# First loads over two queues, and Wo's lo parts in eight pieces on VectorE, in a gated cross-attention block

## The chip, the cores and the metric

The kernel runs on one core of one Trainium2 chip. The metric is the device time of one launch in microseconds; lower is better. Five engines of the core work side by side and meet by semaphores: TensorE (PE, with its weight loads PEld), VectorE (DVE), ScalarE (ACT), GpSimd (POOL) and SyncE (SP). In this kernel SP issues nearly all transfers; ACT issues a few small ones.

## The reference

One block of a gated cross-attention model in fp32: 8 batches, 256 tokens, 1024 features, 32 query heads over 8 key/value heads of 32 features.

```python
def reference(x, ctx_4096, g_xattn, g_ffn, ...):
    # cross-attention of the normalised x over the context
    q = layernorm(x) @ Wq + bq                  # (8, 256, 1024)
    k, v = ctx @ Wk + bk, ctx @ Wv + bv         # (8, 256, 256) each
    w = softmax(q k^T / sqrt(32))               # 4 query heads share one key/value head
    x = x + tanh(g_xattn) * ((w v) @ Wo + bo)
    # feed-forward: one base matrix, and a LoRA mixture of 2 out of 8 experts of rank 16
    h = layernorm(x)
    gates = softmax(top_2(h @ gate_w.T))
    y = h @ base_w.T + base_b + 2.0 * sum_e gates[e] * (h @ A[e].T) @ B[e].T
    return x + tanh(g_ffn) * y
```

## The kernel before

Every matrix product in full precision is made from three products of rounded numbers. An operand is split into a hi part (a copy that rounds, on ACT) and a lo part (raw minus hi, on VectorE or GpSimd); the products hi x hi, hi x lo and lo x hi are added up in PSUM. For the weights Wq and Wo, which share one place in SBUF (`W1`), the lo part overwrites the raw one. Activations and weights both take this way.

Phase A goes over the batches (0, a loop over 1 to 6, and 7 as the last), and in each over eight steps, one for each key/value head. Step s of a batch holds on TensorE: the scores of the next head (`scores`, four fills of the banks sc0 and sc1), half a projection, the rest of the scores, the product with V of the head before (`pv`), the transposed scores of this head with the maximum already in them (`scores_t`), the transpose of the next head's maxima (`maxima_t`) and more of a projection. VectorE's step is: four maxima (`score_max`, L1194), `maxima` (a cast and a subtraction of 8 elements a partition, L1206 and L1208), the division of the output of the head before (`y_out`, L1214 and L1218), then what else falls into the step, and the lo part of a Q projection (`q_lo`, L1162). GpSimd adds the two key chunks of the exponentials (L545), twice in a step. ACT makes the exponentials (L980) and the hi parts. Q and K go through HBM (`q_scratch`, `k_scratch`) and come back stacked (`Qstack`, `Kstack`) for a product over 96 rows, hi and lo parts above one another; `queries_out`, `queries_in`, `keys_out` and `keys_in` on SP do that.

The order of every engine is written out by hand; an engine runs its list strictly in order and each wait holds up all that is behind it. The transfers of one issuer go through one queue.

The start (before the batches): SP loads x, the first quarter of Wq, the context, Wk, then five small biases and gates, Wq 1, Wv, Wq 2 and Wq 3. TensorE makes the first two Q projections (`first_q`) with all hi products ahead of the lo ones, `first_k` in the same manner, then the projections 2 and 3 with `q_proj`, which takes the three products for each k in turn and so needs the lo part of Wq 1 first; then two K pieces, and the scores of head 0. GpSimd makes both halves of the lo part of Wq 0 (L570), then those of Wv (L573) and Wq 3 (L550).

The last batch has no next batch to prepare. Wo is loaded into W1 by quarters of 256 columns (`load_wo`) as soon as the Wq columns in the same place are used; ACT makes the hi parts at the steps 1, 2, 4 and 5 (`WO_STEPS`), and the lo parts are made at the same steps by VectorE (quarters 0 and 2) and GpSimd (quarters 1 and 3). From step 4 on the place of the projections is taken by the first output projection, token chunk 0 of batch 0 (`o_half`, banks pj0 and pj1): the first half of 512 columns in the steps 4 and 5, the second in 6 and 7, each with its hi weights ahead of its lo ones, in four parts of six matmuls. `y_lo` splits the attention outputs at steps 2 and 5.

Phase B follows: output projection, residual, second normalisation, and feed-forward for 16 chunks of 128 tokens. Its first chunk needs the base weights, split by VectorE (`wb_lo`, L1222) between the steps of the first residual, and GpSimd's split of the LoRA B weights (L606).

## Time and profile before

| | |
|---|---|
| time, median of 3 runs | 1001.27 us (999.84 to 1002.18) |
| time of the profiled execution | 1002.87 us |
| its span | 1001.1 us |
| mean granted clock of TensorE | 0.99 |
| TensorE busy | 970.3 us |
| VectorE busy | 665.4 us |
| ScalarE busy | 305.5 us |
| GpSimd busy | 257.1 us |

How to read it: the span is the time from the first to the last instruction of one profiled execution. A busy engine is one with an instruction running; where TensorE is not busy it waits for another engine or a transfer. Phase A ends at about 581 us; the last batch begins at about 513 us. The granted clock is what the chip gave TensorE in a stretch, as a share of 2.4 GHz; it takes the values 1 and 0.5.

### The profile page before, as it was taken

How to read it: one execution, taken by the hardware profiler on the slowest of the kernel's cores; microseconds unless marked ns; L12 is line 12 of the kernel's file. 1: busy time of each engine (PE TensorE's matmuls, PEld its weight loads, DVE VectorE, ACT ScalarE, POOL GpSimd, SP SyncE). 2: the span in 40 equal slices, each digit the busy share in tenths (PEclk: the TensorE clock that was granted, in tenths of full speed). 3: DMA queues.
4: the chain of work that ended last, by engine and by line, in shares of the span. 5: the costliest groups of instructions: out<-in, count | busy, mean ns of one | idle time of the engine just before them, and what ended most of it. 6: DMA issues, size and time to landing. Idle time of an engine off the chain costs nothing.

```text
span 1001.1 us, 19532 instructions
## 1 busy us (share of the span) xinstructions
PE 970.3 (97%) x7056; PEld 849.4 (85%) x7056; DVE 665.4 (66%) x1196; ACT 305.5 (31%) x563; POOL 257.1 (26%) x237
## 2 busy tenths in 40 slices
PE   7899999999999999999997899999999999999997
PEld 6888888888888888888885578999999999999997
DVE  6497787887977878879778887445445555444543
ACT  5254453443543534435444361110111111001100
POOL 4353443433534435335334440000000000000000
PEclk9899999999999999999998899999999999999999
DMA  9743553635545436354475551111111111111111
GB/s 304 219 151 120 169 164 108 195 95 160 167 121 176 151 106 195 95 170 157 121 218 163 179 213 64 64 64 63 63 52 51 45 62 50 55 63 63 63 43 43
DMA packets 97408, 120.70 MB, mean 121 GB/s; under 512 B 9312, under 2 KB 80096, under 8 KB 96864
## 3 DMA queue, kind: packets, MB, share of 16 engines
q1 hardware_dynamic: 95328, 119.74, 37.5%
q10 hardware_dynamic: 2048, 0.53, 0.2%
q8 instruction: 21, 0.34, 0.1%
q14 instruction: 11, 0.09, 0.0%
HBM read 81.96 MB, written 37.75 MB: 120 GB/s over the span
## 4 chain that ended last, share of the span: by engine, by line
PE 78%; DVE 14%; issue 3%; DMA 2%; SPq 1%; POOL 1%; ACT 0%; DVEq 0%; POOLq 0%
PE sc L781 16%; PE pj L668 13%; PE pj L898 13%; PE kvb L898 6%; PE sc L719 5%; PE pvb L750 5%; PE kvb L638 5%; PE tb L737 4%; DVE negmax L1194 3%; DVE rsum L1214 3%; DVE mx L1206 2%; PE kvb L634 2%; PE pvb L754 2%; PE pj L934 2%; PE tb L883 1%
## 5 line engine op out<-in xcount | busy, mean ns | idle before, releaser
L545 POOL TENSOR_TENSOR psum_k<-probT 128x512 f32<-128x512 f32 x128 | 166.0, 1299 | 306.9 <-ACT probT L980 306.9
L1194 DVE TENSOR_REDUCE negmax<-sc 128x2 f32<-128x512 f32 x256 | 164.6, 685 | 83.1 <-PE sc L719 82.8
L668 PE MATMUL pj<-xnT,W_hi 128*128 128x256 f32 x992 | 189.1, 289 | 2.2 <-DVE W_lo L1222 2.2
L668 PEld LDWEIGHTS pj<-xnT,W_hi 128*128 128x128 f32 x992 | 154.0, 191 | 23.2 <-issue 19.8
L980 ACT ACTIVATE probT<-tb 128x512 f32<-128x512 f32 x256 | 137.5, 587 | 64.5 <-PE tb L737 64.3
L781 PE MATMUL sc<-W_hi,yhl 128*128 128x512 f32 x480 | 154.6, 398 | 0.0
L668 PE MATMUL pj<-xnT,W_lo 128*128 128x256 f32 x496 | 140.0, 282 | 0.0
L898 PE MATMUL pj<-Wb_hi,x2T 128*128 128x386 f32 x512 | 134.0, 342 | 0.0
L1214 DVE RECIPROCAL rsum<-pvb 128x256 f32<-128x256 f32 x64 | 111.9, 1748 | 6.3 <-PE pvb L754 6.3
L781 PEld LDWEIGHTS sc<-W_hi,yhl 128*128 128x128 f32 x480 | 90.0, 188 | 21.7 <-issue 0.4
L719 PE MATMUL sc<-Kstack,Qstack 96*128 96x256 f32 x512 | 91.4, 293 | 8.2 <-DVE negmax L1194 3.6
L598 POOL TENSOR_TENSOR veps<-mv,eps 128x1 f32<-128x1 f32 x16 | 5.3, 331 | 360.0 <-DVE mv L1326 360.0
L668 PEld LDWEIGHTS pj<-xnT,W_lo 128*128 128x128 f32 x496 | 94.9, 191 | 0.0
L781 PE MATMUL sc<-W_lo,yhl 128*128 128x512 f32 x240 | 94.8, 395 | 0.0
L719 PEld LDWEIGHTS sc<-Kstack,Qstack 96*128 96x128 f32 x512 | 76.3, 191 | 21.8 <-DVE negmax L1194 12.2
L898 PEld LDWEIGHTS pj<-Wb_hi,x2T 128*128 128x128 f32 x512 | 93.3, 188 | 0.5
L971 ACT ACTIVATE Qhl<-pj,bq_sb 128x256 fp32r<-128x256 f32 x64 | 30.4, 475 | 186.9 <-PE pj L668 185.2
L737 PE MATMUL tb<-Qstack,Kstack 98*128 98x512 f32 x256 | 87.0, 421 | 0.0
L898 PE MATMUL pj<-Wb_lo,x2T 128*128 128x386 f32 x256 | 84.2, 338 | 0.0
L898 PE MATMUL kvb<-Wb_hi,x2T 128*128 128x388 f32 x256 | 67.8, 340 | 1.9 <-DVE x2T L1345 1.6
L750 PE MATMUL pvb<-probT,V 128*32 128x256 f32 x1024 | 69.0, 387 | 0.0
L1248 DVE TENSOR_TENSOR x<-x,bias 128x1024 f32<-128x1024 f32 x16 | 20.2, 1265 | 63.9 <-DMA x<-x 63.9
(143 smaller groups left out, 1541.8 us busy)
## 6 DMA issues: line engine op xcount, KB each, us to landing
Qstack<-q_scratch SPq DMA_DIRECT2D x192, 128.0 KB, 2.6
q_scratch<-Qhl SPq DMA_DIRECT2D x64, 256.0 KB, 2.2
xb<-x SPq DMA_DIRECT2D x16, 512.0 KB, 5.9
ctxb_raw<-ctxT SPq DMA_DIRECT2D x16, 512.0 KB, 5.3
yT_scratch<-y_sb SPq DMA_DIRECT2D x64, 128.0 KB, 1.8
yraw<-yT_scratch SPq DMA_DIRECT2D x16, 512.0 KB, 4.7
x<-x SPq DMA_DIRECT2D x16, 512.0 KB, 3.4
out<-x SPq DMA_DIRECT2D x16, 512.0 KB, 2.6
```

The source lines that it names most:

```text
L545: nc.gpsimd.tensor_tensor(psum_k[:, g, :], probT[:, s % 2, 0, g, :], probT[:, s % 2, 1, g, :], ALU.add).then_inc(pk_ok, 1)
L638: last = nc.tensor.matmul(kvb[:, c * KV:(c + 1) * KV], ctxb[x_][:, k, c * P:(c + 1) * P], Wkv[w][:, k, KV:2 * KV], **flags)
L668: last = nc.tensor.matmul(pj[m % 2][:, 0:T], W1[w][:, k, m * P:(m + 1) * P], xnT[:, h, k, :], start=k == 0 and w == HI and h == HI, stop=k ...
L719: last = nc.tensor.matmul(sc[f % 2][:, i * T:(i + 1) * T], Qstack[0:ROWS, s % AHEAD, 2 * pair + i, qc * P:(qc + 1) * P], Kstack[0:ROWS, s, ...
L737: nc.tensor.matmul(tb[f % 2][:], Kstack[0:ROWS_M, s, kc * P:(kc + 1) * P], Qstack[0:ROWS_M, s % AHEAD, 2 * pair:2 * pair + 2, :].rearrange ...
L750: nc.tensor.matmul(pvb[DH * g:DH * (g + 1), 0:T], V[:, kc, s * DH:(s + 1) * DH], probT[:, s % 2, kc, g, :], start=kc == 0, stop=kc == TC - 1)
L781: last = nc.tensor.matmul(banks[h][:], yhl[:, c, y_, k, :], W1[w][:, k, h * 512:(h + 1) * 512], start=k == 0 and y_ == HI and w == HI, sto ...
L898: last = nc.tensor.matmul(f_bank[g][:, 0:F_AT[g + 1] - F_AT[g]], x2T[:, a, k, :], Wb[w][:, k, F_AT[g]:F_AT[g + 1]], start=k == 0 and (a, w ...
L971: nc.scalar.activation(Qhl[:, m % AHEAD, HI, :], pj[m % 2][:, 0:T], ACT.Identity, bias=bq_sb[:, m:m + 1]).then_inc(qhi_ok, 1)
L980: nc.scalar.activation(probT[:, s % 2, kc, 2 * pair:2 * pair + 2, :].rearrange("p g t -> p (g t)"), tb[f % 2][:], ACT.Exp, scale=SCALE).th ...
L1194: nc.vector.tensor_reduce(negmax[:, s % 2, qc, 2 * pair:2 * pair + 2], sc[f % 2][:].rearrange("p (g k) -> p g k", g=2), axis=AX.X, op=ALU.max,
L1214: nc.vector.reciprocal(rsum[:], pvb[:, T:2 * T]).then_inc(rs_ok, 1)
```

## The change

It has four parts.

- Start, transfers: the five bias and gate loads are issued by ACT ahead of its first work, and Wq 2 and Wq 3 by ACT after its hi part of Wq 1; SP's list loses them. `keys_in(0, 0)` comes ahead of `queries_in(0, 1)` on SP, `queries_out(0, 3)` ahead of `keys_out(0, 1)`.
- Start, arithmetic: VectorE makes the lo part of the first half of Wq 0 (GpSimd still makes the second). The projections 2 and 3 (`second_q`) take all products with hi weights of both first, then those with lo weights. ACT's and VectorE's lists are put into an order that fits.
- Last batch: the lo parts of Wo are made by VectorE alone, in eight pieces of 2 x 512 elements a partition (`wo_lo`), at the steps given by `WO_ROWS`; `y_lo(0, 0)` goes from step 2 to step 3. `first_o` takes the hi weights of the first half, two lo matmuls of it, the hi weights of the second half, and then the other lo ones, in eight slots of six matmuls. `load_wo(0)` stands ahead of the Q and K loads of step 0.
- First feed-forward chunk: GpSimd's split of the LoRA B weights waits until VectorE's last base split is done.

```diff
+        WO_ROWS = {0: (), 1: (), 2: (0, 1), 3: (2,), 4: (3,), 5: (), 6: (4,), 7: (5, 6, 7)}
+        YLO_STEPS = (3, 5)
...
 # SP, start
             load_wkv(0)
-            for dst, src in ((bq_sb[:], bq), (bk_sb[:], bk), ...):
-                sp.dma_start(dst, src).then_inc(c_ld, DMA)
             load_w1(wq, 1, wq_ld)
             load_wkv(1)
-            for i in range(2, N_W1):
-                load_w1(wq, i, wq_ld)
...
             keys_out(0, 0)
+            keys_in(0, 0)
             queries_in(0, 1)
-            keys_in(0, 0)
             queries_out(0, 2)
+            queries_out(0, 3)
             keys_out(0, 1)
-            queries_out(0, 3)
...
 # SP, batch
+                    if last and s == 0:
+                        load_wo(0)
                     if not (first and s == 0) and s <= XT_STEP:
                         sp.wait_ge(st_full, E_FILLS * unit(b, s))
...
 # GpSimd
-            for m in range(2):
-                cols = slice(m * P, (m + 1) * P)
-                pool.wait_ge(wqhi_ok[0], m + 1)
-                nc.gpsimd.tensor_tensor(W1[LO][:, :, cols], ...).then_inc(wqlo_ok[0], 1)
+            pool.wait_ge(wqhi_ok[0], 2)
+            nc.gpsimd.tensor_tensor(W1[LO][:, :, P:2 * P], ...).then_inc(wqlo_1b, 1)
...
-                    if last and s in (WO_STEPS[1], WO_STEPS[3]):
-                        i = WO_STEPS.index(s)
-                        pool.wait_ge(wohi_ok, i + 1)
-                        nc.gpsimd.tensor_tensor(w1_columns(W1[LO], i), ...).then_inc(wolo_ok[i // 2], 1)
...
             pool.wait_ge(wbhi_ok[WB_LB], 1)
+            pool.wait_ge(wblo_ok[WB_LB - 1], 1)
             nc.gpsimd.tensor_tensor(Wlb[LO][:], Wlb[RAW][:], ...).then_inc(wblo_ok[WB_LB], 1)
...
 # TensorE
+            def second_q():
+                pe.wait_ge(wqhi_ok[1], 1)
+                for m in range(2, AHEAD):
+                    pe.wait_ge(pj_free, pj_q(0, m) - 1)
+                    for k in range(KC):
+                        for h in (HI, LO):
+                            nc.tensor.matmul(pj[m % 2][:, 0:T], W1[HI][:, k, m * P:(m + 1) * P], xnT[:, h, k, :], ...)
+                pe.wait_ge(wqlo_ok[1], 1)
+                for m in range(2, AHEAD):
+                    for k in range(KC):
+                        last = nc.tensor.matmul(pj[m % 2][:, 0:T], W1[LO][:, k, m * P:(m + 1) * P], xnT[:, HI, k, :], ...)
+                    last.then_inc(pj_full, 1)
...
+            def first_o(slot):
+                with_hi = [[(h, k, y_, HI) for k in range(KC) for y_ in (HI, LO)] for h in range(2)]
+                with_lo = [[(h, k, HI, LO) for k in range(KC)] for h in range(2)]
+                order = with_hi[0] + with_lo[0][:2] + with_hi[1] + with_lo[0][2:] + with_lo[1]
+                for h, k, y_, w in order[6 * slot:6 * slot + 6]:
+                    if k == 0 and (y_, w) == (HI, HI):
+                        if h == 0:
+                            pe.wait_ge(ylo_ok, 1)
+                            pe.wait_ge(pj_free, PJ * B)
+                        pe.wait_ge(wohi_ok, (h + 1) * N_W1 // 2)
+                    if w == LO and k % 2 == 0:
+                        pe.wait_ge(wolo_ok, 4 * h + k // 2 + 1)
+                    last = nc.tensor.matmul(pj[h][:], yhl[:, 0, y_, k, :], W1[w][:, k, h * 512:(h + 1) * 512], ...)
...
             first_k()
-            for m in range(2, AHEAD):
-                q_proj(0, m, 0)
-                q_proj(0, m, 1)
+            second_q()
...
 # ACT, start
+            for dst, src in ((bq_sb[:], bq), (bk_sb[:], bk), ...):
+                act.dma_start(dst, src).then_inc(c_ld, DMA)
             x_apply(0, 0)
...
             q_hi(0, 0)
+            q_hi(0, 1)
             w1_hi(wq_ld, 1, wqhi_ok[1])
-            q_hi(0, 1)
+            for i in range(2, N_W1):
+                act.dma_start(w1_columns(W1[RAW], i), w1_columns(wq, i)).then_inc(wq_ld[i], DMA)
+            k_hi(0, 0)
             wkv_hi(1)
-            k_hi(0, 0)
+            q_hi(0, 2)
+            q_hi(0, 3)
             w1_hi(wq_ld, 2, wqhi_ok[2])
-            q_hi(0, 2)
+            k_hi(0, 1)
             w1_hi(wq_ld, 3, wqhi_ok[3])
-            q_hi(0, 3)
-            k_hi(0, 1)
...
 # VectorE
+            def wo_lo(n):
+                h, k = n // 4, n % 4 * 2
+                to_lo(wohi_ok, (h + 1) * N_W1 // 2, [w[:, k:k + 2, h * 512:(h + 1) * 512] for w in W1], wolo_ok)
...
+            to_lo(wqhi_ok[0], 1, [w[:, :, 0:P] for w in W1], wqlo_ok[0])
             for h in range(2):
                 ctx_lo(0, h)
+            dve.wait_ge(c_ld, 5 * DMA)
+            q_lo(0, 0)
             wkv_lo(0)
-            dve.wait_ge(c_ld, 5 * DMA)
-            for m in range(2):
-                q_lo(0, m)
+            q_lo(0, 1)
             w1_lo(wqhi_ok[1], 1, 1, wqlo_ok[1])
...
+                    if last and s == NKV - 1:
+                        for n in WO_ROWS[s]:
+                            wo_lo(n)
                     if u1:
                         y_out(*u1)
...
-                    if last and s in (WO_STEPS[0], WO_STEPS[2]):
-                        i = WO_STEPS.index(s)
-                        w1_lo(wohi_ok, i + 1, i, wolo_ok[i // 2])
-                    if last and s in Y_STEPS:
-                        y_lo(0, Y_STEPS.index(s))
+                    if last and s < NKV - 1:
+                        for n in WO_ROWS[s]:
+                            wo_lo(n)
+                    if last and s in YLO_STEPS:
+                        y_lo(0, YLO_STEPS.index(s))
```

## Rows read from the trace of the kernel before

**Rows 1.** The page: busy time by engine; transfers (instruction xcount, KB each, us to landing).
```profile
PE 970.3 (97%) x7056; PEld 849.4 (85%) x7056; DVE 665.4 (66%) x1196; ACT 305.5 (31%) x563; POOL 257.1 (26%) x237
...
q_scratch<-Qhl SPq DMA_DIRECT2D x64, 256.0 KB, 2.2
```

**Rows 2.** TensorE's waits, 0 to 62 us: total us, times, longest us.
```profile
PE sc L719 <- DMA Kstack<-k_scratch: 2.7, 1, 2.7
PE pj L668 <- DVE W_lo L1222: 2.2, 1, 2.2
```

**Rows 3.** The chain that ended last, 0 to 50 us: start us, us, what.
```profile
22.22 8.26 DMA q_scratch<-Qhl
...
35.42 2.72 DMA Kstack<-k_scratch
...
43.96 1.43 PE kvb L638 x12
```

**Rows 4.** Timelines of the start: start us, us, engine, line, operation; idle before, releaser.
```profile
4.47 5.07 SPq L342 DMA_DIRECT2D bq_sb<-bq  x1
...
19.52 2.28 DVE L1222 TENSOR_TENSOR Wkv_lo<-Wkv_raw,Wkv_hi 128x2048 fp32r<-128x2048 f32 x1
...
20.18 1.92 ACT L1011 ACTIVATE W_hi<-W_raw 128x2048 fp32r<-128x2048 f32 x1 [1.22 <-DMA W_raw<-wq]
...
23.19 1.91 ACT L1011 ACTIVATE Wkv_hi<-Wkv_raw 128x2048 fp32r<-128x2048 f32 x1 [0.74 <-DMA Wkv_raw<-wkv]
...
32.25 5.25 POOL L550 TENSOR_TENSOR W_lo<-W_raw,W_hi 128x2048 fp32r<-128x2048 f32 x1 [2.48 <-ACT W_hi L1011]
```

**Rows 5.** Busy time in stretches; after the engines granted clock, DMA share, GB/s.
```profile
27.00:28.00 1.00, 1.00 (x7) 1.00 (x6) 0.00 (x0) 1.00 (x1) 1.00 (x1) 0.50 1.07 378
...
526.00:532.00 6.00, 4.23 (x42) 2.75 (x41) 5.57 (x9) 4.07 (x6) 1.63 (x1) 1.00 0.54 170
...
545.00:546.00 1.00, 1.00 (x4) 0.86 (x4) 0.00 (x0) 0.50 (x2) 0.00 (x0) 0.50 0.86 266
```

**Rows 6.** TensorE's waits, 500 to 640 us.
```profile
PE sc L727 <- DVE mx L1208: 6.7, 2, 3.4
PE sc L719 <- DVE negmax L1194: 3.6, 3, 1.7
PE kvb L898 <- DVE Wb_lo L1222: 1.9, 1, 1.9
```

**Rows 7.** Timelines of the last batch and of what follows it.
```profile
518.67 2.67 DVE L1194 TENSOR_REDUCE negmax<-sc 128x2 f32<-128x512 f32 x4
...
527.45 2.56 DVE L1194 TENSOR_REDUCE negmax<-sc 128x2 f32<-128x512 f32 x4
...
536.63 4.53 POOL L589 TENSOR_TENSOR W_lo<-W_raw,W_hi 128x2048 fp32r<-128x2048 f32 x1
...
537.75 3.44 DVE L1206 CAST mx<-negmax 128x8 fp32r<-128x8 f32 x1
...
564.48 2.57 DVE L1194 TENSOR_REDUCE negmax<-sc 128x2 f32<-128x512 f32 x4
...
575.25 1.13 PE L781 MATMUL pj<-W_hi,yhl 128*128 128x512 f32 x4
...
580.65 0.39 PE L781 MATMUL sc<-W_hi,yhl 128*128 128x512 f32 x1
...
596.47 7.13 DVE L1222 TENSOR_TENSOR Wb_lo<-Wb_raw,Wb_hi 128x2320 fp32r<-128x2320 f32 x2
```

**Rows 8.** Line 1222, VectorE's splits, 500 to 620 us: ns min/median/max, first and last start.
```profile
L1222 DVE TENSOR_TENSOR Wb_lo<-Wb_raw,Wb_hi x4: 2522/2689/4649, 585.2 to 601.0; 128x2320 fp32r<-128x2320 f32 x4
L1222 DVE TENSOR_TENSOR yhl<-yraw,yhl x3: 1216/1853/2179, 533.0 to 611.0; 128x1024 fp32r<-128x1024 f32 x3
L1222 DVE TENSOR_TENSOR W_lo<-W_raw,W_hi x2: 2912/2916/2921, 524.2 to 553.2; 128x2048 fp32r<-128x2048 f32 x2
```

**Rows 9.** Tile ctxb_lo, 0 to 45 us: its splits on VectorE.
```profile
L1222 DVE TENSOR_TENSOR ctxb_lo<-ctxb_raw,ctxb_hi x2: 1640/2522/3404, 14.6 to 16.2; 128x1024 fp32r<-128x1024 f32 x2
```

More of the change, by code:

```diff
@@ L684, in first_q @@
                 for m in range(2):
-                    pe.wait_ge(wqlo_ok[0], m + 1)
+                    pe.wait_ge((wqlo_ok[0], wqlo_1b)[m], 1)
                     for k in range(KC):
                         last = nc.tensor.matmul(pj[m][:, 0:T], W1[LO][:, k, m * P:(m + 1) * P], xnT[:, HI, k, :],
+                                                start=False, stop=k == KC - 1)
+                    last.then_inc(pj_full, 1)
[5 more added lines that the diff above has]
+                        for h in (HI, LO):
+                            nc.tensor.matmul(pj[m % 2][:, 0:T], W1[HI][:, k, m * P:(m + 1) * P], xnT[:, h, k, :],
+                                             start=k == 0 and h == HI, stop=False)
+                pe.wait_ge(wqlo_ok[1], 1)
+                for m in range(2, AHEAD):
+                    for k in range(KC):
+                        last = nc.tensor.matmul(pj[m % 2][:, 0:T], W1[LO][:, k, m * P:(m + 1) * P], xnT[:, HI, k, :],
                                                 start=False, stop=k == KC - 1)
@@ L756, in pv, with o_half @@
                 last.then_inc(pv_full, 1)
-            def o_half(b, c, h, banks, parts=(0, 1, 2, 3)):
+            def o_half(b, c, h):
                 n = TC * b + c
-                if 0 in parts:
-                    pe.wait_ge(ylo_ok, n + 1)
-                    if isinstance(b, int) and b == 0:
-                        if c == 0:
-                            pe.wait_ge(pj_free, PJ * B)
-                            pe.wait_ge(wohi_ok, (h + 1) * N_W1 // 2)
-                        else:
-                            pe.wait_ge(max_ok, S_FILLS * B * NKV)
-                    else:
-                        pe.wait_ge(x1_ok, 2 * (n - 1) + h + 1)
-                passes = ((HI, HI), (HI, LO), (LO, HI))
-                order = [(k, y_, w) for k in range(KC) for y_, w in passes]
-                if isinstance(b, int) and b == 0 and c == 0:
-                    order.sort(key=lambda at: at[2] == LO)
-                n_part, final = len(order) // 4, order[-1]
-                order = order[n_part * parts[0]:n_part * (parts[-1] + 1)]
-                for k, y_, w in order:
-                    if isinstance(b, int) and b == 0 and c == 0 and (k, y_, w) == (0, HI, LO):
-                        pe.wait_ge(wolo_ok[h], N_W1 // 2)
-                    last = nc.tensor.matmul(banks[h][:], yhl[:, c, y_, k, :], W1[w][:, k, h * 512:(h + 1) * 512],
-                                            start=k == 0 and y_ == HI and w == HI,
-                                            stop=(k, y_, w) == final)
-                if 3 in parts:
-                    last.then_inc(o_full, 1)
@@ new lines, in o_half @@
+                pe.wait_ge(ylo_ok, n + 1)
+                if isinstance(b, int) and b == 0:
+                    pe.wait_ge(max_ok, S_FILLS * B * NKV)
+                else:
+                    pe.wait_ge(x1_ok, 2 * (n - 1) + h + 1)
+                for k in range(KC):
+                    for y_, w in ((HI, HI), (HI, LO), (LO, HI)):
+                        last = nc.tensor.matmul(sc[h][:], yhl[:, c, y_, k, :], W1[w][:, k, h * 512:(h + 1) * 512],
+                                                start=k == 0 and y_ == HI and w == HI, stop=k == KC - 1 and y_ == LO)
@@ new lines, in o_half @@
+                last.then_inc(o_full, 1)
+            def first_o(slot):
[6 more added lines that the diff above has]
+                            pe.wait_ge(ylo_ok, 1)
+                            pe.wait_ge(pj_free, PJ * B)
+                        pe.wait_ge(wohi_ok, (h + 1) * N_W1 // 2)
+                    if w == LO and k % 2 == 0:
+                        pe.wait_ge(wolo_ok, 4 * h + k // 2 + 1)
+                    last = nc.tensor.matmul(pj[h][:], yhl[:, 0, y_, k, :], W1[w][:, k, h * 512:(h + 1) * 512],
+                                            start=k == 0 and (y_, w) == (HI, HI), stop=w == LO and k == KC - 1)
+                    if w == LO and k == KC - 1:
+                        last.then_inc(o_full, 1)
@@ L869, in _ @@
             all_batches(pe, batch)
-            o_half(0, 1, 0, sc)
+            o_half(0, 1, 0)
             pv(B - 1, NKV - 1)
-            o_half(0, 1, 1, sc)
+            o_half(0, 1, 1)
             def x2_transpose(b, c):
@@ L1022, in ctx_hi @@
                 to_hi(ctx_ld[h], DMA * (b + 1), ctxb[HI][:, k, :], ctxb[RAW][:, k, :], ctxhi_ok)
+            for dst, src in ((bq_sb[:], bq), (bk_sb[:], bk), (bv_sb[:], bv.to_broadcast([P, KV])),
+                             (gates[:, 0:1], gx.to_broadcast([P, 1])), (gates[:, 1:2], gf.to_broadcast([P, 1]))):
+                act.dma_start(dst, src).then_inc(c_ld, DMA)
             x_apply(0, 0)
```

20 lines of the change are left out of this document (8 added, 12 removed).

## The prediction, made before the changed kernel was run

> **What bounds the kernel now.** I read the page's busy times first: TensorE is busy 97% of the span [rows 1], so in most places only fewer or faster matmuls would help, and the change removes none. What it can win is the waits in the other 3% and the lowered clock after them. The list of TensorE's waits, taken for the first 62 us and for 500 to 640 us, shows where they are: 4.9 us in the two longest of the start [rows 2] and 12.2 us around the last batch and the first feed-forward chunk [rows 6]. For each I followed the chain of work and the timelines of the other engines.
>
> *Start.* TensorE waits 2.7 us for Kstack, until 38.3. The chain before it is of transfers: the first store of Q heads takes 8.26 us, and Kstack's load 2.72 [rows 3]. Such a store takes 2.2 us in the median of the whole run [rows 1]; this one was issued on SP at 22.22 behind the third and fourth quarters of Wq, of 1 MB each, and 1 MB lands in 3.0 us here (ACT's splits, each waiting for its load, begin at 20.18 and 23.19) [rows 4]. SP's next instruction waits for that store, and K's store stands behind it, though K was ready by 26. That is the stall that counts.
>
> *Last batch.* GpSimd splits two quarters of Wo, 4.53 us each; beside the first of them VectorE's cast of 8 elements a partition takes 3.44 us [rows 7], and TensorE waits for the maxima. This happens twice: 6.7 us [rows 6]. VectorE's own two quarters, 2.91 each [rows 8], put off the next maxima: 3.6 us. After the long waits the granted clock is 0.50 (1.2 instead of 2.4 GHz) [rows 5]: 541 to 548, and two more stretches of 3.3 us; half of the 12 us that TensorE worked there is 6.
>
> *First feed-forward chunk.* VectorE's last two base splits take 7.13 us together while GpSimd splits Wlb beside them [rows 7], and TensorE waits 1.9 us.
>
> **The change: the start.** Without the bias loads (the first held SP for 5.07 us [rows 4]) SP issues Wq 1 and Wv earlier, but the DMA engines are full anyway (share 1.07 still at 27 us [rows 5]), so I leave Wq 1 at 20.2 and Wv at 23.2. ACT's five bias issues stand before work that it only gets at 7 us: 0 if short; if the first cost 5.07 there too, ACT would be some 2 us late, most of it hidden by the wait for Wk. VectorE takes half of the first Wq split, 1.2 us, ahead of the ctx splits, and GpSimd does one half instead of two; but first_k's lo part waits for Wkv_lo at 21.8 [rows 4] in both versions, so this is worth 0. Then second_q needs only the hi part of Wq 1 (ACT is done with it at 22.1 [rows 4]) and the 2.2 us wait for the lo part [rows 2] goes. Its 48 matmuls and the 24 of two K pieces, at 0.12 us each (12 in 1.43 [rows 3]), run from 22.9 to 31.5. Before, this work ended at 35.5, with 1.7 us of it lost to the low clock.
>
> The transfers: the first Q store is issued at 19.5 instead of 22.2, lands behind Wv near 24.5, and the Q loads follow at once. ACT issues Wq 2 and 3 after its split of Wq 1, from 22.1 on (k_hi stands behind these two issues, about 1 us). K is ready at 24.9; its store, at 25.8, shares the engines with 2 MB of weights: 0.9 MB on SP's queue at half of the 350 GB/s that 1 MB in 3.0 us means takes it to 29.5 or 30.5, and the three Kstack loads land 3 us later, at 33 to 34. TensorE starts its scores at 33.7 in place of 38.3: 4.6 us won. Bounds: 6.8 (the transfers keep ahead of TensorE's 31.5) and 0 (on two queues it all takes as long as on one).
>
> Late next is Wq 3: split by ACT until 33.9, then by GpSimd in 5.25 us (from 32.25 before [rows 4]). VectorE's first cast of the maxima comes near 37.4, inside it, as in the last batch. I take 0.6 us off (0 to 2): 4.0 us are left. Wv's lo part, as large, ends near 31, before its use at 34.
>
> The Trainium skill ("DMA: Bandwidth & Descriptors", section "Issuing engines are not separate DMA queues") says that all issuers' transfers run on the same 16 DMA engines, so that a second issuer only saves issue time. By that rule the start would win nothing, which is rival B; the row of 8.26 against 2.2 us speaks of order within one queue rather than of bandwidth.
>
> **The change: the last batch.** I follow VectorE's steps by the start of their four maxima. Step 1 runs from 518.67 to 527.45, 8.78 us [rows 7], with 2.91 of Wo in it: 5.9 us of its own work (0.4 of that the Q split, absent from step 4 on). A piece is 1024 elements a partition; a split of that size (y) takes 1.22 undisturbed, 1.85 and 2.18 with GpSimd at work beside it [rows 8]. A quarter of 2048 shows the same surplus: 2.91 [rows 8] against 2.28 [rows 4]. So I take 1.15 a piece and 0.6 per step.
>
> Step 1 has no piece now: 8.78 less TensorE's wait of 1.7 in it [rows 6], about 7.0. Steps 2 (two pieces) and 3 (a piece and a y split): 5.9 + 2.9 = 8.8 each. Steps 4, 5 and 6 (a piece or a split): 5.5 + 1.75 = 7.2 each. The maxima of step 6 start at 518.67 + 7.0 + 17.6 + 14.4 = 557.7 instead of 564.48. From there TensorE took 10.8 us to step 7 (575.25 [rows 7]), 3.4 of them the wait [rows 6] and 1.7 the low clock: 5.6 are left, and step 7 begins at 563.3. In it VectorE does its last three pieces first, until 568.8; TensorE's last matmuls wait 0.8 for them, and the step takes 6.0 us instead of 5.4: it ends at 569.3 against 580.65 [rows 7]. That is 11.4 us.
>
> What moves along: Wo 0 is loaded ahead of a Q and a K load on SP, which land 3.0 us later; both are used some 10 us later: 0 (up to 3.0 without that cover). The hi pass of the second half begins half a step earlier and needs Wo 3 split by ACT, which is ready about when TensorE asks: 0 to 1.3 us, inside VectorE's longer step. GpSimd's new wait for wblo holds up its Wlb split and the normaliser of chunk 1 behind it; TensorE needs both some 6 us later: 0.
>
> The last two base splits, without GpSimd, take 5.0 us (2.52 each [rows 8]) instead of 7.13; with everything before them 11.4 us earlier I find TensorE's wait there at 0.7 instead of 1.9: 1.2 us won.
>
> The clock: steps 2 and 3 leave TensorE idle for about 1.7 us each. The 1.7 us wait in step 1 was followed by full clock [rows 5], a shorter one in step 5 by 0.50. I charge 1.2 us (0 to 4).
>
> The Trainium skill ("GPSIMD Engine Reference", section "8. Key points") says that GpSimd shares its SBUF interfaces with VectorE instructions that have two SBUF inputs. That speaks against the pieces: each has two, and GpSimd still adds 16 times in this batch. It is the mechanism of rival D.
>
> **Sum.** 4.0 + 11.4 + 1.2 - 1.2 = 15.4 us. The profiled execution took 1002.87 (span 1001.1), so it would take 987.5; it lay 1.6 above the median of the runs, so the median goes from 1001.27 to 985.9.
>
> **Rivals.** A, more is won: the transfers keep ahead, no cast is blocked, no low clock: 6.8 + 11.4 + 1.9 and another 2 of the low clock in the start [rows 5] make 22: 979. For it: the low clock followed mostly the longest waits. Against: VectorE's longer steps. B, the second queue wins nothing at the start, as the Q and K transfers run at half rate: 1001.3 - 11.4 = 990. C, the clock falls after each of VectorE's long steps and puts off TensorE's part of the next by 1.2 us, five times: 6 us are given back: 992. Against: the full clock after step 1. D, slower: each piece is held by GpSimd's sums as the longer ctx split was in the start, 3.4 us for 1024 elements [rows 9]: 8 x 2.25 = 18 us more, all of it on VectorE's path, which binds there: 1001.3 - 15.4 + 18 = 1004. It decides from 3.1 us a piece; the last batch showed at most 2.18. E, it does not do what it says: ACT is held at its two weight issues as SP was at its bias load, 5 us; K comes later by that, and the start loses 1 us: 1001.3 - 10.4 = 991.
>
> **Chances.** Forecast 0.48 (982 to 990), A 0.20, B 0.13, C 0.10, E 0.05, D 0.04. The range 977 to 994 leaves out D and the ends of A and C. Faster by over 0.2% (2 us, about what a measurement of this kernel can tell from no change) 0.94, within it 0.02, slower 0.04.
>
> **What would show it.** Right: the first scores near 33.7; no GpSimd split after 500 before the base weights, and no cast above 0.5 us there; eight Wo pieces of 1.2 to 1.8 us; step 7 some 16 us earlier than 575 (12 of its own, 4 of the start); base splits of 2.5 us. Wrong: the first Q store lands after 28; the first cast is held 2 us or more by GpSimd's Wq 3; pieces above 2.2 us; a granted clock of 0.50 in steps 2 to 5; TensorE waiting for W_hi in step 5.

## The result and the profile after

The changed kernel takes 996.12 us in the median (992.3 to 1000.29, 22 runs) beside 1000.64 for the kernel before on the same chips (22 runs). The ratio is 0.9949, with a 95% interval of 0.9936 to 0.9962: 5.1 us won by the ratio (4.5 between the medians), where 15.4 were forecast and the range, 977 to 994 us, is missed by 2. The profiled execution took 993.43 us (span 991.6). It is 9.4 below the profiled one of before; 3.0 of that lie in the loop over the batches, which the change doesn't touch (from V's evacuation in batch 0 to that in batch 6 it is 399.2 us before, 396.2 here, and 399.3 again in the kernel with the changed start alone). In the profiles of all kernels here this stretch takes 395.7 to 399.9 us, so the 3.0 is spread from one launch to the next, and each stage is compared by itself.

*Start.* The longest of TensorE's waits from 0 to 62 us (us in total, times, longest) and pieces of the chain that ended last (start us, us, what), both of the changed kernel:

```profile
PE sc L728 <- DMA Kstack<-k_scratch: 4.9, 1, 4.9
```

```profile
25.02 7.71 DMA k_scratch<-Khl
...
33.57 2.66 DMA Kstack<-k_scratch
```

The wait for Wq 1's lo part [rows 2] is gone, but the one for Kstack has grown from 2.7 to 4.9 us. The stall of 8.26 us in Q's store [rows 3] is there again one store later, with 7.71 us on K's. TensorE had done all it had by 31.4, as forecast, and then stood. A window (from:to, length; busy time and instructions of PE, PEld, DVE, ACT, POOL; granted clock, DMA share, GB/s) shows what followed:

```profile
35.00:41.00 6.00, 4.63 (x22) 4.66 (x23) 1.70 (x3) 0.00 (x0) 4.10 (x1) 0.50 0.89 269
```

TensorE began its scores at 36.37 instead of 38.28 and worked its next 4.63 us at the lower level (granted clock 0.50); half of that, 2.3 us, is lost. The kernel before lost some 1.7 us in the same place: its granted clock is 0.57 from 39 to 43 us, with TensorE busy all the time. V's evacuation in batch 0 (the addition that moves V from PSUM into SBUF), the first fixed point behind all of this, starts at 50.20 instead of 51.53.

*Last batch.* The evacuations of V in the batches 6 and 7 on VectorE's timeline, first in the kernel before, then in the changed one; with the latter the maxima and splits of the last batch, some rows left out (start us, us; xcount is how many follow one another):

```profile
450.76 0.69 DVE L1155 TENSOR_TENSOR V<-kvb,bv_sb 128x512 f32<-128x512 f32 x1 [0.91 <-PE kvb L638]
518.08 0.68 DVE L1155 TENSOR_TENSOR V<-kvb,bv_sb 128x512 f32<-128x512 f32 x1
```

```profile
446.38 0.69 DVE L1170 TENSOR_TENSOR V<-kvb,bv_sb 128x512 f32<-128x512 f32 x1 [0.91 <-PE kvb L631]
516.32 0.69 DVE L1170 TENSOR_TENSOR V<-kvb,bv_sb 128x512 f32<-128x512 f32 x1 [1.07 <-PE kvb L631]
516.97 1.29 DVE L1209 TENSOR_REDUCE negmax<-sc 128x2 f32<-128x512 f32 x2
524.58 2.56 DVE L1209 TENSOR_REDUCE negmax<-sc 128x2 f32<-128x512 f32 x4
533.41 2.56 DVE L1209 TENSOR_REDUCE negmax<-sc 128x2 f32<-128x512 f32 x4
539.42 2.17 DVE L1237 TENSOR_TENSOR W_lo<-W_raw,W_hi 128x1024 fp32r<-128x1024 f32 x1
543.05 1.27 DVE L1209 TENSOR_REDUCE negmax<-sc 128x2 f32<-128x512 f32 x2
550.83 2.56 DVE L1209 TENSOR_REDUCE negmax<-sc 128x2 f32<-128x512 f32 x4
558.35 1.29 DVE L1209 TENSOR_REDUCE negmax<-sc 128x2 f32<-128x512 f32 x2 [0.55 <-PE sc L728]
561.55 0.17 DVE L1221 CAST mx<-negmax 128x8 fp32r<-128x8 f32 x1
564.42 6.75 DVE L1237 TENSOR_TENSOR W_lo<-W_raw,W_hi 128x1024 fp32r<-128x1024 f32 x4
589.11 5.04 DVE L1237 TENSOR_TENSOR Wb_lo<-Wb_raw,Wb_hi 128x2320 fp32r<-128x2320 f32 x2
```

TensorE's waits from 500 to 640 us, and the first matmul after step 7 on its timeline, in the changed kernel:

```profile
PE tb L746 <- DMA Qstack<-mT: 3.6, 3, 2.1
PE sc L728 <- DVE negmax L1209: 2.3, 3, 1.7
PE pj L794 <- DVE yhl L1237: 1.9, 1, 1.9
PE pj L794 <- ACT W_hi L1021: 0.8, 1, 0.8
```

```profile
573.30 0.40 PE L777 MATMUL sc<-W_hi,yhl 128*128 128x512 f32 x1
```

The 6.7 us for mx [rows 6] are gone, and the cast that took 3.44 us [rows 7] takes 0.17, as every cast of the last batch does. Waits stand in their place that the kernel before doesn't list; the three longest are for the maxima's rows in Qstack, for what the list calls y's lo part (*The waits of steps 3 to 5*, below, shows that it was another) and for Wo's hi part. From the maxima of step 1 to the end of step 7 it was 61.98 us [rows 7]; it is 56.33 now (516.97 to 573.30). The period of V's evacuation just before has grown from 67.32 to 69.94 us. The last two base splits take 5.04 us instead of 7.13 [rows 7], and the wait of 1.9 us for them [rows 6] is gone.

| part | forecast, us won | profile, us won | measured alone or by taking it back |
|---|---|---|---|
| start | 4.0 | 1.3 | 1.0 (-0.5 to 2.6) |
| Wo 0 load moved | 0 | -2.6 | -2.0 |
| steps 1 to 7 | 11.4, less 1.2 for the clock | 5.6 | not measured alone |
| base splits | 1.2 | 2.1 | 2.5 (1.1 to 4.0) |

These are 6.4 us in the profile and 5.1 (3.8 to 6.4) by the ratio.

How far one profile can be trusted is seen from the kernels of the next section, as far as they share a stage with one of these two. V's evacuation in batch 0 starts at 51.5 to 52.5 us in three kernels with the old start and at 49.6 to 51.2 in seven with the changed one; between the means the start wins 1.6. The period of V's evacuation before the last batch is 66.6 to 67.3 us in ten kernels with the Wo 0 load in its old place and 68.7 to 71.1 in seven with it ahead, so this loss stands clear of the spread. From V's evacuation in batch 7 to the end of step 7 it is 62.1 to 62.6 us in three kernels with the old last batch and 55.5 to 59.4 in seven with the changed one: 3 to 7 us, of which the 5.6 is one draw.

### The profile page after: what moved, and what is told of

Same layout as the page of the kernel before. It is cut to its first block, busy times and chain, and to the rows that moved or that the text cites. A ratio compares the mean times of both kernels' runs of the same rounds, so it can differ in the third digit from the quotient of the medians.

```text
span 991.6 us, 19535 instructions
## 1 busy us (share of the span) xinstructions
PE 965.4 (97%) x7056; PEld 847.3 (85%) x7056; DVE 659.3 (66%) x1203; ACT 304.3 (31%) x563; POOL 244.2 (25%) x234
## 4 chain that ended last, share of the span: by engine, by line
PE 80%; DVE 14%; DMA 2%; issue 2%; ACT 1%; POOL 0%; ACTq 0%; SPq 0%; DVEq 0%; POOLq 0%
PE sc L777 16%; PE pj L661 14%; PE pj L908 13%; PE kvb L908 6%; PE sc L728 5%; PE pvb L759 5%; PE kvb L631 5%; PE tb L746 4%; DVE rsum L1229 3%; DVE negmax L1209 3%; PE kvb L627 2%; PE pvb L763 2%; DVE mx L1221 2%; PE pj L944 2%; DVE W_lo L1237 1%
## 5 line engine op out<-in xcount | busy, mean ns | idle before, releaser
L661 PE MATMUL pj<-xnT,W_hi 128*128 128x256 f32 x960 | 182.0, 288 | 0.0
L661 PEld LDWEIGHTS pj<-xnT,W_hi 128*128 128x128 f32 x960 | 148.1, 190 | 21.1 <-issue 20.1
L661 PE MATMUL pj<-xnT,W_lo 128*128 128x256 f32 x480 | 135.0, 281 | 0.0
L661 PEld LDWEIGHTS pj<-xnT,W_lo 128*128 128x128 f32 x480 | 91.2, 190 | 0.0
L1268 DVE TENSOR_TENSOR x<-x,bias 128x1024 f32<-128x1024 f32 x16 | 20.2, 1260 | 65.9 <-DMA x<-x 65.9
```

The lines of the kernel that those rows point to most:

```text
L661: last = nc.tensor.matmul(pj[m % 2][:, 0:T], W1[w][:, k, m * P:(m + 1) * P], xnT[:, h, k, :], start=k == 0 and w == HI and h == HI, stop=k ...
```

## The experiments

All ratios are to the kernel before, with 95% intervals, on the same chip as the kernel itself.

**The two halves of the change.** *start_only* has the start of the changed kernel and the rest of the one before; *last_only* the reverse.

> The kernel before with the parts of the change at the start alone (bias loads and Wq 2 and 3 issued by ACT, second_q, the new orders). Theory from the two traces: the start is worth little, because K's store (issued at 25.0 us) only lands at 32.7 us, when the 2 MB of Wq 2 and 3 on ACT's queue are through. Then the first scores start near 36.4 us in place of 38.3, TensorE works at half clock after its wait, and the time falls by 1 to 2 us, to 999. The sum of the prediction said 4.0 us: 996.6. Rival: the trace of the changed kernel was a bad draw for the start, and the scores begin at 33 to 34.

> The kernel before with the parts of the change in the last batch and the first feed-forward chunk alone. By the two traces these gain 5.6 us in steps 1 to 7 and 2.1 us at the base splits, and lose 2.6 us in step 0, where TensorE waits 2.1 us for the maxima rows of Qstack: 5 us together, 995.5. If the parts of the change help each other, it is under 3 us: above 997.6. The sum of the prediction said 11.4: 989.

start_only: 999.86 us, ratio 0.999 (0.9974 to 1.0005). K's store takes 7.4 us there too, and TensorE waits 4.6 us for Kstack. last_only: 995.39 us, 0.9942 (0.9923 to 0.9961). So what can be measured of the gain lies behind the loop, and the start's term of 4.0 us came to 1 or 2.

**One wait alone.** *blo_alone* is the kernel before and one line:

```diff
             pool.wait_ge(wbhi_ok[WB_LB], 1)
+            pool.wait_ge(wblo_ok[WB_LB - 1], 1)
```

> The kernel before with one wait of the change alone: GpSimd splits the low-rank base weights only after VectorE has split the four pieces of Wb. Theory: VectorE's two splits, which took 7.13 us beside GpSimd's, take 5.0, TensorE's wait for Wb_lo goes from 1.9 to 0 or 0.3, and 1.2 to 2.1 us are won: 0.998 to 0.9988, near what rounds can tell. Rival: the low-rank weights are then what comes late, a wait for Wlb_lo of 1 us or more takes its place, and the ratio is 0.9995 or more.

998.51 us, ratio 0.9975 (0.996 to 0.9989). Its last two base splits on VectorE's timeline, and GpSimd's behind them:

```profile
595.25 5.04 DVE L1223 TENSOR_TENSOR Wb_lo<-Wb_raw,Wb_hi 128x2320 fp32r<-128x2320 f32 x2
```

```profile
600.44 2.42 POOL L607 TENSOR_TENSOR Wlb_lo<-Wlb_raw,Wlb_hi 128x1024 fp32r<-128x1024 f32 x1 [9.88 <-DVE Wb_lo L1223]
```

That one line wins 2.5 us (1.1 to 4.0), about half of what the whole change does, and GpSimd's delay costs nothing that shows among TensorE's waits. The 1.2 of the forecast took off 0.7 for a rest of the wait; there was none.

**The Wo 0 load.** *wo_back* is the changed kernel with `load_wo(0)` behind the Q and K loads of step 0 again, as before the change.

> The changed kernel with one thing undone: the load of Wo's first quarter stands behind the Q and K loads of step 0 again. Theory: this load of 1 MB, put ahead, holds up the small transfers of the maxima rows on ACT's queue, and costs the 2.1 us wait plus the half clock after it. Then the wait for Qstack<-mT in step 0 is below 0.3 us, no stretch of 0.50 follows it, and the time falls by 3 to 4 us against the changed kernel, to 992.5. Rival: the maxima rows are late for another reason (the yT loads, or the end of the loop over the batches): wait and time stay, 996.

993.65 us, 0.9929 (0.991 to 0.9949): 2.0 us below the changed kernel by the ratios (the intervals overlap), and the period of V's evacuation is 66.77. The timeline of the changed kernel has the reason (SPq and ACTq rows are issues; of the matmuls' row the brackets are read):

```profile
504.96 0.61 SPq L328 DMA_DIRECT2D W_raw<-wo  x1
...
505.85 0.65 ACTq L1006 DMA_DIRECT2D Qstack<-mT  x1
...
511.02 0.73 PE L746 MATMUL tb<-Qstack,Kstack 98*128 98x512 f32 x2 [2.07 <-DMA Qstack<-mT]
```

The maxima's rows are 4 KB each, go through ACT's queue, and are released 5.2 us after the last of their issues, with 1 MB issued just ahead of them on SP's; the transfers of the trace show nothing of ACT's queue between 505.2 and 508.5. With the load back, the waits of steps 4 and 5 were longer (2.6 for what is listed as y's lo part, 1.6 for W_hi) and steps 1 to 7 took 1.6 us more, so part of the 2.6 us was only moved.

**Why K's store takes 7.7 us.** In the changed kernel ACT issues Wq 2 and 3 at 19.5 and 20.2, 5 us ahead of K's store. *wq3_late* issues Wq 3 only when Kstack has come:

```diff
-            for i in range(2, N_W1):
-                act.dma_start(w1_columns(W1[RAW], i), ...)
+            act.dma_start(w1_columns(W1[RAW], 2), ...)
...
+            act.wait_ge(ks_ld[0], STACK * DMA)
+            act.dma_start(w1_columns(W1[RAW], 3), ...)
             w1_hi(wq_ld, 3, wqhi_ok[3])
             maxima_out(0, 0)
```

> The changed kernel, but ACT issues Wq 3 only when Kstack's first half has landed; Wq 2 stays as it is. Theory Q: a small transfer on SP's queue is reported done only once the bulk on the other queue that was ahead of it is through. With 1 MB less in flight K's store lands in under 4.5 us from its issue at 25 (7.7 in the changed kernel), the scores begin at 32 to 33, TensorE's wait is 1 to 1.5 us instead of 4.9, and the stretch of half clock goes or shrinks: 3 to 6 us faster than the changed kernel, 991 to 993. Theory H (the prediction's): both queues share the engines by halves; then K's store would have had its 0.9 MB through by 30.5 in any case, and its 7.7 us have another cause that stays: scores near 36, 996. A third possibility: GpSimd's split of Wq 3, now later, blocks the first cast of the maxima: 2 us are given back.

*wq_after_k* keeps 2 MB together, and ACT issues them just after K's store (behind `wkv_hi(1)`, on whose end it waits).

> The changed kernel with ScalarE issuing Wq 2 and Wq 3 only when its hi part of Wv is done, at about 25.3, just after K's store is issued (25.0) instead of 5 us before it. Theory (the report of a store waits for what was issued ahead of it, on either queue): K's store is reported in 2.3 to 3.3 us, near 28, though 2 MB flow beside it; Kstack's load then comes in behind the 2 MB, at 31.5 to 32.5, and the first maxima start at 32 to 33.5 instead of 37.2. Some of it is given back where GpSimd splits Wq 3 beside VectorE's first casts, 2 to 4 us; the V evacuation of batch 0 comes at 48 to 50 instead of 50.2. Rival (shared bandwidth): the store takes 6 to 8 us as in the changed kernel, whose 2 MB were half through when it was issued, and the first maxima come at 37 or later.

The landing of what touches `k_scratch` and is issued before 34 us, K's store and Kstack's three loads, in wq3_late and in wq_after_k; with the latter, SP's timeline:

```profile
DMA to landing us min/median/max: 2.4/2.7/4.4
```

```profile
DMA to landing us min/median/max: 2.6/7.4/8.1
```

```profile
26.36 0.58 SPq L349 DMA_DIRECT2D k_scratch<-Khl  x1
28.97 1.84 SPq L358 DMA_DIRECT2D Kstack<-k_scratch  x3
```

In wq3_late the store is the longest, 4.4 us against 7.7 in the changed kernel. In wq_after_k it is the shortest: issued at 26.36, it was there at 28.97, 2.6 us later, although ACT issued 2 MB at 26.96. What each queue moved (packets, MB, share of the 16 DMA engines; q1 has SP's transfers, q10 ACT's) tells why. First the changed kernel from 22.05, where SP issues its second Q store, to 25.5, and from 25.5 to 32; then wq_after_k from 27 to 28.5 and from 28.5 to 33:

```profile
q10 hardware_dynamic: 1024, 1.04, 98.5%
q1 hardware_dynamic: 35, 0.06, 4.7%
```

```profile
q10 hardware_dynamic: 992, 0.99, 50.5%
q1 hardware_dynamic: 844, 0.91, 47.0%
```

```profile
q1 hardware_dynamic: 265, 0.26, 55.4%
q10 hardware_dynamic: 10, 0.01, 5.2%
```

```profile
q10 hardware_dynamic: 1105, 1.12, 91.7%
q1 hardware_dynamic: 7, 0.00, 0.2%
```

In the changed kernel SP's queue all but stood for 3.4 us while ACT's moved its first 1 MB; the 0.06 MB is the end of the first Q store. The second one, issued at 22.05, took 6.3 us. From 25.5 on the two queues moved side by side, by halves, and the 0.9 MB that ends with K's store (the second Q store, three Q loads, K's store) was through at 32; the store was reported at 32.75. In wq_after_k K's store had been moved before ACT's 2 MB began to flow, so its 2.6 us say nothing on sharing; there it is Kstack's loads, issued from 28.97 on, that stood until 33. So both count: what another issuer has put ahead, and after that the half of the bandwidth. Why SP's queue stood stays open.

The Trainium skill ("DMA: Bandwidth & Descriptors", section "Queues, rings and completion order") has a rule that would delay the report alone: a DMA's semaphore increment is a strongly ordered write, which lands only after every earlier write of its DMA engine, across its queues. No run here shows it apart from the late data; in wq3_late ACT's queue moved nothing after 27.5, and the store, issued at 25.95, came at 30.3.

But nothing was won: Kstack's three loads came in behind the 2 MB and took 7.1 to 8.1 us (2.3 to 2.7 in the changed kernel), and TensorE waited 5.2 us for them. wq_after_k takes 999.01 us, 0.9977 (0.9956 to 0.9997). My expectation had the loads at 32; they came after 36. wq3_late, with the store at 4.4 us and the first maxima 2.4 us earlier, takes 1000.19, 0.9991 (0.9979 to 1.0003). ACT's timeline in it shows where its gain went:

```profile
41.20 1.91 ACT L1021 ACTIVATE W_hi<-W_raw 128x2048 fp32r<-128x2048 f32 x1 [7.95 <-DMA W_raw<-wq]
43.02 0.25 ACT L999 ACTIVATE mT<-sc 16x128 f32<-16x128 f32 x1
```

ACT stood at Wq 3's load for 8 us, with the copy of the maxima, whose source was ready at 40.5, behind it. That explains its profile (996.09, the lowest of its times), not all of its median; the rest stays open.

**Following the start's gain.** *wq3_behind* is wq3_late with `w1_hi(wq_ld, 3, ...)` behind the maxima's copy and rows; *wq3_dve* is that with Wq 3's lo part made by VectorE at the end of its first step instead of by GpSimd; *wq_after_k_dve* is wq_after_k with both of these edits.

> The changed kernel, with Wq 3 again issued only when the first three pieces of Kstack have landed, and this time its hi part is made by ScalarE behind the first maxima's copy and rows, so that ScalarE doesn't stand at a load while the maxima wait. Theory Q (the report of K's store waits for the bulk that ScalarE issued ahead of it): K's store takes 4.4 us, the first maxima start at 34.8 instead of 37.2, their copy at about 40.5 instead of 42.7, and the V evacuation of batch 0 at 48.0 to 48.8 instead of 50.2: 1.4 to 2.2 us won, a ratio to the kernel before of 0.993 against the 0.995 of the changed kernel. Rival (the start is bounded by Wq's own 3 MB, in whatever order they come): Wq 3's hi and lo parts are now what is late, TensorE waits for them at the seventh projection, and the V evacuation comes at 50 or later: 0.995 or more.

> The kernel with Wq 3 issued behind Kstack and its hi part made behind the maxima's rows, but with its lo part made by VectorE at the end of its first step instead of by GpSimd. Theory: with Wq 3 moved, the first maxima came 3.7 us earlier (33.5 against 37.2) and all of it was given back at 43.96, where VectorE's cast of the second unit's maxima took 3.96 us beside GpSimd's 4.51 us split of Wq 3, the mechanism that the last batch of the kernel before shows. Without that split the cast takes 0.2 and the V evacuation of batch 0 comes at 47.5 to 49 instead of 52.0 (50.2 in the changed kernel): 1.5 to 2.5 us below the changed kernel, a ratio to the kernel before of 0.9925 to 0.9935. Rival (TensorE's own work and its clock set the end of the start: the granted clock falls when it waits, and it makes up the time in any case): the V evacuation stays at 50 or later, 0.995 or more.

> The kernel before it in this call, with Wq 3's hi part made behind the first maxima's rows and its lo part by VectorE at the end of its first step, as in the kernel with the split on VectorE. Theory: both things that gave the start's gain back are then gone: no cast beside a GpSimd split of weights (0.2 us each), and Wq 3 has landed by 33, so that the maxima's rows of the first two units (a wait of 2.1 us with Wq 3 behind Kstack) find an empty queue. The V evacuation of batch 0 starts at 46 to 48 instead of 50.2, and the time is 2.5 to 4 us below the changed kernel: a ratio of 0.991 to 0.9925. Rival (the first batch makes it up, as TensorE's work until the next fixed point is the same): V evacuation at 49 or later, 0.9945 or more.

wq3_behind: 996.53 us, 0.9956 (0.9935 to 0.9977). wq3_dve: 995.97, 0.9947 (0.9927 to 0.9966). wq_after_k_dve: 997.67, 0.9969 (0.9952 to 0.9985). Timelines of wq3_behind (first and second fence: VectorE, then GpSimd):

```profile
43.96 3.96 DVE L1222 CAST mx<-negmax 128x8 fp32r<-128x8 f32 x1
```

```profile
43.38 4.51 POOL L549 TENSOR_TENSOR W_lo<-W_raw,W_hi 128x2048 fp32r<-128x2048 f32 x1 [13.49 <-ACT W_hi L1021]
```

The first maxima come 3.7 us earlier than in the changed kernel (33.51 against 37.24), and then a cast of 8 elements a partition ends when GpSimd's split ends: the same 4 us as in the last batch before [rows 7]. With the split on VectorE, wq3_dve casts in 0.17 us, and V's evacuation in batch 0 is at 48.34, 1.9 us ahead of the changed kernel, as expected (both_best, below, has the same start and reaches it at 49.88, so part of this is spread); but a wait of 2.1 us for the maxima's rows is new, with Wq 3 in flight, and no gain can be told in its time. wq_after_k_dve has no blocked cast and still reaches V's evacuation only at 53.01: Kstack made TensorE wait 6.3 us. Each removal worked where it was made, and the next small transfer behind the 2 MB, or the next small operation beside GpSimd, took the place.

**The waits of steps 3 to 5.** On wo_back, *ylo_first* makes y's lo part ahead of the piece in step 3; *by_halves* takes the lo weights of the first half before the hi weights of the second; *last_best* does both:

```diff
-                order = with_hi[0] + with_lo[0][:2] + with_hi[1] + with_lo[0][2:] + with_lo[1]
+                order = with_hi[0] + with_lo[0] + with_hi[1] + with_lo[1]
```

> The changed kernel with the Wo 0 load back behind Q's and K's loads, and in step 3 VectorE makes y_lo of the first token half ahead of the piece of Wo instead of behind it. Theory (TensorE's list is in order, so its first slot of the output projection, which needs y_lo, holds up the scores behind it): the wait for yhl of 1.9 to 2.6 us in step 4 goes, step 3 to 4 of VectorE's maxima (9.6 us) takes 7.5 to 8, and 1.5 to 2.2 us are won against the kernel with the load back: a ratio of 0.991. Rival (VectorE is the bound of these steps, with 7 to 8 us of its own work in each): the order within VectorE's list changes nothing, the next wait (for W_hi in step 5) takes over, 0.993.

> The changed kernel with the Wo 0 load back behind Q's and K's loads, and the first output projection by halves: hi weights, then lo weights of the first half, then the second half. Theory: what the new order asks for early is the second half's hi weights, in step 5, where TensorE waited 0.8 to 1.6 us for them; by halves they are wanted only in step 6, the lo pieces of the first half are there by 551, and the second half's lo pieces are wanted at the same place as before. So the wait for W_hi goes, no wait for W_lo of over 0.7 us comes, and the time is 0.5 to 1.5 us below that of the kernel with the load back (ratio 0.9929), some 992.5. Rival (the order hides the pieces): with the first half's lo weights asked for in step 5 TensorE waits there for a piece, the ratio is 0.994 or more.

> The changed kernel with the Wo 0 load back, y_lo made ahead of the piece in step 3, and the output projection by halves. Alone, each of the two left the other's wait: y_lo first gave TensorE a wait of 3.4 us for the second half's hi weights, by halves left 2.6 us for y_lo. Theory: together both go, the maxima of step 7 start at 555.5 to 557 where the period before is the same (557.95 with by halves alone), and the time is 1.5 to 2.5 us below either (993.8, 994.3): a ratio of 0.991. Rival (VectorE's list, full from 530 to 565, or the next load in line binds): 0.9925 to 0.993.

ylo_first: 994.33 us, 0.9928 (0.9904 to 0.9953). by_halves: 993.76, 0.993 (0.9905 to 0.9955). last_best: 995.62, 0.995 (0.9931 to 0.9968). All three gains failed to come. In by_halves the wait for W_hi went and the 2.6 us listed for y's lo part stayed. In ylo_first the one for W_hi grew to 3.4 us, and the 2.6 us did not go either: the list now puts them to "issue". VectorE's and TensorE's rows, first in wo_back, then in ylo_first, show what TensorE waited for:

```profile
541.56 0.47 DVE L1176 SCALAR_TENSOR_TENSOR Qhl<-pj,bq_sb,Qhl 128x256 fp32r<-128x256 f32 x1
...
542.14 1.86 PE L793 MATMUL pj<-W_hi,yhl 128*128 128x512 f32 x6 [2.61 <-DVE yhl L1236]
```

```profile
539.24 1.86 DVE L1236 TENSOR_TENSOR yhl<-yraw,yhl 128x1024 fp32r<-128x1024 f32 x1
...
542.15 0.47 DVE L1176 SCALAR_TENSOR_TENSOR Qhl<-pj,bq_sb,Qhl 128x256 fp32r<-128x256 f32 x1
...
542.73 1.64 PE L793 MATMUL pj<-W_hi,yhl 128*128 128x512 f32 x6 [2.62 <-issue]
```

In ylo_first y's lo part was there at 541.10, and TensorE started at 542.73. In both it starts 0.11 us after the end of VectorE's last `q_lo`, which frees the bank that `first_o` writes (its wait on `pj_free`) and stands behind both splits in VectorE's list. So the order of the two splits could not help; a kernel with that `q_lo` ahead of them was not run. In last_best ACT comes on top:

```profile
554.69 1.91 ACT L1020 ACTIVATE W_hi<-W_raw 128x2048 fp32r<-128x2048 f32 x1 [5.43 <-DMA W_raw<-wo]
...
557.45 1.06 ACT L989 ACTIVATE probT<-tb 128x512 f32<-128x512 f32 x2
```

On its timeline it stands 5.4 us at the load of Wo 3 with the exponentials of the step behind it; TensorE's list shows 3.6 us on ACT's probT. *wo3_early* is last_best with that load one step earlier:

```diff
-                    if last and s == 4:
-                        load_wo(3)
...
                     for q in q_made(b, s, last):
                         queries_out(*q)
+                    if last and s == 3:
+                        load_wo(3)
```

> The kernel with the Wo 0 load back, y_lo first and the projection by halves, with the load of Wo 3 issued at the end of step 3, behind Q 7's store, instead of in step 4 behind Q 7's loads. Theory: after both other waits were gone, ScalarE's own list was what came late: in step 5 it stands at the load of Wo 3 (2.6 to 3.6 us) with the exponentials behind it, and TensorE then waits for them (3.6 us on ScalarE's probabilities). Issued 3 to 5 us earlier the load is there in time, that wait is under 1 us, the maxima of step 7 start at 556 to 557.5 instead of 559.8, and 2 to 3 us are won: a ratio of 0.992 to 0.993 against 0.995. Rival (transfers: the load then takes the queue from Q 7's store and loads, so that these come late instead): a wait for Q's or the maxima's rows of 1.5 us or more takes its place, 0.9945 or more.

991.6 us (989.18 to 992.2), ratio 0.9898 (0.9877 to 0.992): 10 us below the kernel before, 5 below the changed one, better than expected (the interval overlaps that of wo_back). ACT's row and the maxima of step 7 on VectorE's timeline (559.82 in last_best):

```profile
551.04 1.91 ACT L1020 ACTIVATE W_hi<-W_raw 128x2048 fp32r<-128x2048 f32 x1 [2.78 <-DMA W_raw<-wo]
```

```profile
555.71 1.29 DVE L1208 TENSOR_REDUCE negmax<-sc 128x2 f32<-128x512 f32 x2 [0.55 <-PE sc L727]
```

The wait for ACT's probT fell from 3.6 to 0.9 us, and one of 2.3 for the maxima's rows is new. The 2.6 us for the bank are still there. From V's evacuation in batch 7 to the end of step 7 the profile shows 57.96 us, 2.0 less than last_best; this is what was expected, and the rest of the 5 us between the ratios is not explained. The early load was not run without the other two edits, so whether it needs them is not shown.

**Start and last batch together.** *both_best* is last_best with the start of wq3_dve, *start_and_wo3* is wo3_early with the start of wq_after_k_dve.

> The edits of the two other kernels of this call together: Wq 3 behind Kstack and split by VectorE, the Wo 0 load back, y_lo first, by halves. They touch stages 450 us apart, so their gains should add: 1.5 to 2.5 us from the start and 1.5 to 2.5 us from the last batch below the kernel with the load back alone (ratio 0.9929), that is 0.988 to 0.990, about 989.5. If the start's gain is given back (the rival of the first), 0.991.

> The start of the kernel before it in this call together with the last batch of the kernel with Wo 3 early (ratio 0.9898). Theory: the two are 450 us apart and add up: 2.5 to 4 us less, a ratio of 0.986 to 0.9875, about 987.5. Rival (the start's gain is given back within the first batch): 0.9895 to 0.991.

both_best: 994.65 us, 0.9933 (0.991 to 0.9956), within the spread of last_best. start_and_wo3: 993.9, 0.9923 (0.9903 to 0.9943), above wo3_early by about what its start loses (V's evacuation in batch 0 at 53.24 against 50.63), though the intervals overlap. No start tried here wins more over the changed one than can be told from the spread.

## Why the prediction was wrong

- **Start, 4.0 us: wrong.** The arithmetic was right (TensorE through its K pieces at 31.4, no wait for Wq 1's lo part). The step that failed is the landing of K's store by 29.5 to 30.5: it landed at 32.75, and the scores began at 36.37 instead of 33.7. The half of the bandwidth came, 0.91 MB on SP's queue beside 0.99 on ACT's, but the term was too small: the 0.9 MB began at 25.5 (the forecast's two ends mean 24.4 or 25.4), took 6.5 us instead of 5.1 (140 GB/s, not 175), and the report came 0.75 us after them. Before that SP's queue had moved next to nothing for 3.4 us behind ACT's first 1 MB; ACT's issues, which the forecast had at 22.1, came at 19.47 and 20.16, ahead of the second Q store. So the row of 8.26 us in Q's store, read as order within one queue, did not show that a second queue gets past the bulk. These 2.7 us are all that is missing: the 0.6 charged for a blocked cast did not come (0.17 us), and the stretch at 0.50 cost 0.6 more than before. So the start won little, as in rival B, and the rule of the Trainium skill on a second issuer ("DMA: Bandwidth & Descriptors", section "Issuing engines are not separate DMA queues"), set aside in the forecast, agrees with start_only's ratio of 0.999.
- **The Wo 0 load, 0: wrong.** I looked at the Q and K loads, which had their cover, and not at the 4 KB of maxima on ACT's queue, which had none. It cost 2.6 us in the profile and 2.0 by taking it back; that this is near the 3.0 us priced for the Q and K loads without cover is luck, as these were not what came late.
- **Steps 1 to 7, 11.4 us less 1.2: half of it came.** The mechanism was right: no GpSimd split, casts of 0.17 us, pieces of 1.5 to 2.2, step 2 in 8.83 us (8.8 forecast). Mis-sized were step 1 (7.6 for 7.0), step 3 (9.64 for 8.8: TensorE waits 1.9 us for the bank that the last `q_lo` frees behind the piece and y's split), steps 4 and 5 (7.78 and 7.52 for 7.2 each), 2.4 us in all; and what follows the maxima of step 6 to the end of step 7, 14.95 us instead of 11.6. There four pieces run in one row of 6.75 us on VectorE, which is busy 13.21 of the 14 us from 560 on, and TensorE waits in turn for a piece, a sum and a maxima row:

```profile
560.00:574.00 14.00, 11.20 (x82) 6.79 (x81) 13.21 (x13) 6.30 (x12) 5.99 (x4) 1.00 0.59 217
```

  Two of the forecast's signs of error were seen: W_hi in step 5, 0.8 us (1.6 in wo_back, 3.4 in ylo_first), and the lower clock in step 3, behind the wait of 1.7 us for the maxima of step 2's pieces. It lasted some 3.4 us, of which half, 1.7, is lost where 1.2 was charged:

```profile
536.00:539.00 3.00, 3.00 (x23) 1.72 (x12) 2.10 (x3) 1.00 (x3) 0.00 (x0) 0.51 0.38 119
```

- **Base splits, 1.2 us: right in kind, too small.** 2.1 in the profile, 2.5 (1.1 to 4.0) alone: the rest of 0.7 us that the forecast left of TensorE's wait is not there.
- **The range.** It reached to 994, and the median is 996.1: the start won 1 or 2 us instead of 4.0, steps 1 to 7 half of their 11.4, and the loss by the Wo 0 load stood at nothing. The sign was right.

## What to carry to other kernels

A small transfer that others wait for can be held up by the bulk issued ahead of it, on another issuer's queue too: place bulk loads by what must not stand behind them, and price a moved load by every small transfer that it is moved past, those of other issuers too. Where several short waits follow one another through in-order lists, removing one mostly shows the next; of the edits to the steps 3 to 5 only the last, the earlier load for ACT, won time. Where an instruction waits for several things, check in the program and by the end times which came last before removing the one that the list names: here the list named y's lo part, and the bank was free later. Look for the cheap single edit: one wait that kept GpSimd off VectorE's splits was about half of the change's gain.

## What the runs showed of the hardware

- Behind another issuer's bulk, transfers stood: a Q store of 256 KB issued by SP at 22.05, with 2 MB issued by ACT from 19.47 on, took 6.3 us, and in 3.4 of these SP's queue moved 0.06 MB and ACT's 1.04. After that the two queues shared by halves (0.91 and 0.99 MB in 6.5 us). Kstack's loads took 7.1 to 8.1 us behind 2 MB of ACT's; maxima rows of 4 KB on ACT's queue were released 5.2 us after their issue behind 1 MB of SP's.
- ACT's issues of Wq 2 and 3 didn't wait for its split of Wq 1, which stands ahead of them in its list; the forecast had them behind it, at 22.1. ACT's timeline in the changed kernel:

```profile
19.47 0.67 ACTq L1052 DMA_DIRECT2D W_raw<-wq  x1
19.65 1.90 ACT L1021 ACTIVATE W_hi<-W_raw 128x2048 fp32r<-128x2048 f32 x1
20.16 0.75 ACTq L1052 DMA_DIRECT2D W_raw<-wq  x1
```

- A cast of 8 elements a partition took 3.96 us, beside a GpSimd split of 4.51.
